# A fused two-layer kernel: one cycle per half pair, three rotating PSUM banks, and VectorE's work in TensorE's order

## What was changed

Each half pair becomes one cycle on TensorE: the scores of the half's last two units; a middle of preparations and layer-1 steps, taken in turn (`MIDDLE`); the scores of the next half's first two units; all four weighted matmul pairs of the half; and where one is due, a round of `y`. The three banks outside scores and sums are given in rotation to everything in the middle and to the `y` rounds (`X_ORDER`), and each user waits for the user three places before it. A `y` round no longer accumulates in its bank; VectorE adds it to `y_sb`. VectorE reads the sums' bank twice and writes the high and low parts directly, where it copied first and split the copy. VectorE and ScalarE go through their work in the order of `MIDDLE`. The tanh results get other buffers, to hold four units and more. In what follows unchanged renamings are left out.

```diff
-TH_SLOTS = 8
-TOGETHER = 2
+HALVES = 2 * PAIRS
...
-L1_STATS_SLOT, L1_ROWS_SLOT = 3, 5
-L1_SLOTS = sorted([2, 7, 9, 10, 13, 15] + [j * 8 + u for j in range(2, 8) for u in (0, 1, 2, 5, 7)] + [28, 44, 60])
-Y_GROUP = [group_of_step(("C", 1) if r == 0 else ("D", r + 1)) + 1 for r in range(ROUNDS)]
...
+L1_IN_HALF = [0, 1, 1, 2, 2, 4, 2, 4, 2, 4, 2, 4, 2, 4, 2, 3]
+assert sum(L1_IN_HALF) == NL
+PREP_IN_HALF = [("pu", "pv", "pj"), ("tu", "tv")]
+PREP_K = {"pu": 1, "pv": 2, "tu": 3, "tv": 4}
+def middle_of(h):
+    at = sum(L1_IN_HALF[:h])
+    steps = L1_STEPS[at:at + L1_IN_HALF[h]]
+    preps = [(kind, h // 2) for kind in PREP_IN_HALF[h % 2]]
+    work = []
+    while steps or preps:
+        work += steps[:1] + preps[:1]
+        steps, preps = steps[1:], preps[1:]
+    if h == L1_AT["norm", 0]:
+        work = [w for w in work if w[0] != "norm"] + [("norm", 0)]
+    return work
+L1_AT = {}
+for _h in range(HALVES):
+    for _s in L1_STEPS[sum(L1_IN_HALF[:_h]):sum(L1_IN_HALF[:_h + 1])]:
+        L1_AT[_s] = _h
+Y_AT = [L1_AT[("C", 1) if r == 0 else ("D", r + 1)] + 1 for r in range(ROUNDS)]
+MIDDLE = [middle_of(h) for h in range(HALVES)]
+X_BANKS = 3
+X_ORDER = []
+for _h in range(HALVES):
+    X_ORDER += MIDDLE[_h] + [("y", r) for r in range(ROUNDS) if Y_AT[r] == _h]
+while len(X_ORDER) % X_BANKS:
+    X_ORDER.append(("none", 0))
+X_AT = {w: n for n, w in enumerate(X_ORDER) if w[0] != "none"}
+def is_prep(work):
+    return work[0] in ("pu", "pv", "pj", "tu", "tv")
+def bank_user_before(work, among):
+    n = X_AT[work]
+    for back in range(X_BANKS, len(X_ORDER) + 1, X_BANKS):
+        user = X_ORDER[(n - back) % len(X_ORDER)]
+        if user[0] != "none" and among(user):
+            return user, back > n
+    assert False, work
...
-        prep_bank, l1_bank, y_bank = bank[5], bank[6], bank[7]
-
-        last_banks = [l1_bank] + bank[0:6]
+        x_banks = bank[5:8]
+
+        last_banks, last_y_bank = [bank[6]] + bank[0:6], bank[7]
+
+        def x_bank(work):
+            return x_banks[X_AT[work] % X_BANKS]
...
-        th_low = take(TH_SLOTS // 2, T)
-        o_s = take(2, T)
+        th_first = [take(4, T), take(4, T)]
+
+
+        def th_of(un):
+
+            half, blk = un // TB, un % TB
+            tiles = th_first[half % 2] if blk < 2 else th_second
+            return tiles[:, blk % 2 * 2:blk % 2 * 2 + 2]
...
             def evac_o(g, j, o, some_before):
 
+                total = sums[:, o, j % 2:j % 2 + 1]
                 dve.wait_ge(s_out, g * 8 + 4 * (o + 1))
                 if some_before:
-                    dve.wait_ge(s_ol, g * 2 - 1 + o)
-                nc.vector.tensor_scalar(o_s[:, o], o_bank[:], sums[:, o, j % 2:j % 2 + 1], None, ALU.add)\
+                    dve.wait_ge(s_pj_full, g)
+                nc.vector.tensor_scalar(o_hl[:, o, 0], o_bank[:], total, None, ALU.add).then_inc(s_oh, 1)
+                dve.wait_ge(s_oh, g * 2 + o + 1)
+                nc.vector.scalar_tensor_tensor(o_hl[:, o, 1], o_bank[:], total, o_hl[:, o, 0], ALU.add, ALU.subtract)\
                   .then_inc(s_oe, 1)
 
-            def parts_of_o(g, o, some_before):
-
-                dve.wait_ge(s_oe, g * 2 + o + 1)
-                if some_before:
-                    dve.wait_ge(s_prep_full, prep_index(g, 0) + 1)
-                nc.vector.tensor_copy(o_hl[:, o, 0], o_s[:, o]).then_inc(s_oh, 1)
-                dve.wait_ge(s_oh, g * 2 + o + 1)
-                nc.vector.tensor_tensor(o_hl[:, o, 1], o_s[:, o], o_hl[:, o, 0], ALU.subtract).then_inc(s_ol, 1)
+            def add_y(r, L):
+
+                bk = x_bank(("y", r))
+                dve.wait_ge(s_y, L * ROUNDS + r + 1)
+                if r == 0:
+                    ins = nc.vector.tensor_copy(y_sb[:], bk[:])
+                else:
+                    dve.wait_ge(s_yadd, L * ROUNDS + r)
+                    ins = nc.vector.tensor_tensor(y_sb[:], bk[:], y_sb[:], ALU.add)
+                ins.then_inc(s_yadd, 1)
...
+                for h in range(HALVES):
+                    j, o = h // 2, h % 2
+                    g = i * PAIRS + j
+                    some_before = second or j
+                    for work in MIDDLE[h]:
+                        if work[0] == "pu":
+                            prep_u(g, g + 1 if some_before else None, (j + 1) % 2)
+                        elif work[0] == "pv":
                             prep_v(g, (j + 1) % 2)
-                        if u == UNITS - 1:
-                            parts_of_o(g, 1, second or j)
-                        if j == PAIRS - 1 and u == 0:
-                            dve.wait_ge(s_prep_full, prep_index(g - 1, 2) + 1)
-                            split_rows(i + 1)
+                        elif work[0] == "pj":
+                            if some_before:
+                                add_g(i, j)
+                        elif not is_prep(work) and second:
+                            l1(work, i - 1, x_bank(work))
+                    if h == HALVES - 3:
+                        dve.wait_ge(s_prep_full, prep_index(g, 2) + 1)
+                        split_rows(i + 1)
+                    if second and h == L1_AT["back", 0]:
+                        l1_statistics(i - 1)
+                        l1_rows(i - 1)
+                    evac_o(g, j, o, some_before)
+                    for r in range(ROUNDS):
+                        if second and Y_AT[r] == h:
+                            add_y(r, i - 1)
...
+                for h in range(HALVES):
+                    j = h // 2
+                    g = i * PAIRS + j
+                    q = g + 1 if second or j else None
+                    tanh_unit(i, h * TB + 2)
+                    tanh_unit(i, h * TB + 3)
+                    for work in MIDDLE[h]:
+                        if work[0] == "pu":
+                            prep_raw(g, 1, u_raw, sums[:, 1], (j + 1) % 2, q, x_bank(work))
+                        elif work[0] == "pv":
+                            prep_raw(g, 2, v_raw, sums[:, 0], (j + 1) % 2, q, x_bank(work))
+                        elif work[0] == "tu":
+                            prep_tok(g, 3, u_tok, (j + 1) % 2, q, x_bank(work))
+                        elif work[0] == "tv":
+                            prep_tok(g, 4, v_tok, (j + 1) % 2, q, x_bank(work))
+                        elif work[0] != "pj" and second:
+                            l1(work, i - 1, x_bank(work))
+                    for ahead in range(h * TB + 4, h * TB + 6):
+                        if h == HALVES - 1:
+                            tanh_unit(i + 1, ahead - PAIRS * UNITS)
+                        else:
+                            tanh_unit(i, ahead)
...
+            def wait_bank(work, i, second):
+                def emptied(user, i):
+                    kind, n = user
+                    g = i * PAIRS + n
+                    if kind == "pj":
+                        pe.wait_ge(s_pj_free, g)
+                    elif is_prep(user):
+                        pe.wait_ge(s_prep_free, prep_index(g, PREP_K[kind]) + 1)
+                    elif kind == "y":
+                        pe.wait_ge(s_yadd, (i - 1) * ROUNDS + n + 1)
+                    else:
+                        wait_emptied(pe, user, i - 1)
+                user, in_batch_before = bank_user_before(work, lambda w: second or is_prep(w) and w != ("pj", 0))
+                if not second and in_batch_before:
+                    return
+                emptied(user, i - 1 if in_batch_before else i)
+                if in_batch_before and not is_prep(user):
+                    user, _ = bank_user_before(work, is_prep)
+                    emptied(user, i - 1)
...
-                for u in range(TOGETHER):
-                    scores(i, u)
-                for j in range(PAIRS):
+                for h in range(HALVES):
+                    j = h // 2
                     g = i * PAIRS + j
-                    for u in range(UNITS):
-                        un = j * UNITS + u
-                        if u % TOGETHER == 0:
-                            for ahead in range(un + TOGETHER, min(un + 2 * TOGETHER, PAIRS * UNITS)):
-                                scores(i, ahead)
-                            for now in range(un, un + TOGETHER):
-                                weighted(i, now, not second)
-                            if second and un // TOGETHER in Y_GROUP:
-                                y_round(Y_GROUP.index(un // TOGETHER), i - 1)
-                        if u == 1 and (second or j):
-                            project(g, j)
-                        if u in (2, 3, 5, 6):
-                            prep(g, {2: 1, 3: 2, 5: 3, 6: 4}[u], (j + 1) % PAIRS, i if j < PAIRS - 1 else i + 1)
-                        if second and un in L1_SLOTS[:NL]:
-                            l1(next(steps), i - 1, [l1_bank])
+                    scores(i, h * TB + 2)
+                    scores(i, h * TB + 3)
+                    for work in MIDDLE[h]:
+                        kind = work[0]
```

(153 more changed lines are left out.)

102 lines of the change are left out of this document (40 added, 62 removed).

## The computation

```python
xn = layernorm(x)                                       # x: 8 batches x 512 tokens x 128
# layer 0, attention: 16 channels c of rank 64
qz_u = xn @ U.T * s ; qz_v = xn @ V.T * s               # s = 0.03125; to (b, c, t, 64)
F   = einsum('bcsr,bctr->bcst', qz_u, qz_v)             # scores
qh  = sigmoid(F)                                        # computed as tanh(F/2)
o_u = einsum('bcst,bctr->bcsr', qh, qz_v)               # weighted sums
o_v = einsum('bcst,bcsr->bctr', qh, qz_u)
G   = (o_u @ U + o_v @ V) * s
x   = x + G + routed_experts(xn)                        # 8 experts with a small attention each
# layer 1: linear attention through running sums over tokens, and a feed-forward
xn = layernorm(x)
k, q = elu(xn@Wk)+1, elu(xn@Wq)+1 ; v = xn@Wv
y  = (products of projections of k, v, summed over tokens, times projections of q)
y  = (y / max(sum(z*q), 1e-6)) @ Wo
x  = x + y + (silu(xn@Wg) * (xn@Wu)) @ Wd
```

## The kernel as it stood

| | before |
|---|---|
| time, median of 3 runs | 1723.36 us (1723.13 to 1723.6) |
| the profiled execution's own time | 1722.63 us |
| its span in the trace | 1719.8 us |
| TensorE busy (matmuls) | 1571.3 us, 91% |
| VectorE busy | 876.7 us, 51% |
| ScalarE busy | 789.4 us, 46% |
| one tanh of a unit, 128x1024 (ScalarE) | 1.02 us, x512 |
| mean granted TensorE clock | 0.98 |

### One profiled run, no edit

One profiled execution on the slowest core, in us unless ns is written; L12 is line 12 of the kernel. 1 busy time (PEld: TensorE's weight loads), 2 busy tenths in 40 slices (PEclk: granted clock), 3 DMA queues, 4 the chain that ended last, 5 costly groups with the idle time before them and its releaser, 6 DMA issues.

```text
span 1719.8 us, 25552 instructions
## 1 busy us (share of the span) xinstructions
PE 1571.3 (91%) x8452; PEld 858.1 (50%) x8452; DVE 876.7 (51%) x1634; ACT 789.4 (46%) x1177; POOL 59.1 (3%) x45
## 2 busy tenths in 40 slices
PE   3798699999999999989999999999998999999977
PEld 1666654444545444554445444544454445544444
DVE  8766833335454454445444544454444544454447
ACT  1245045555544544545454544455444545454431
POOL 5100400000000000000000000000000000000000
PEclk8799899999999999999999999999999999999998
DMA  5012000000000000000000000000000000000000
GB/s 186 1 30 60 6 1 1 1 1 1 1 1 8 2 1 1 1 9 1 1 1 9 1 1 1 9 1 1 1 1 9 1 1 1 8 1 1 1 7 6
DMA packets 19866, 16.03 MB, mean 9 GB/s; under 512 B 1505, under 2 KB 18017, under 8 KB 19585
## 3 DMA queue, kind: packets, MB, share of 16 engines
q1 hardware_dynamic: 19376, 12.17, 2.5%
q0 software_dynamic: 336, 1.97, 0.3%
HBM read 9.94 MB, written 2.10 MB: 7 GB/s over the span
## 4 chain that ended last, share of the span: by engine, by line
issue 86%; PE 6%; DVE 5%; POOL 1%; ACT 1%; DMA 0%; SPq 0%; DVEq 0%; POOLq 0%; ACTq 0%
PE psum L1026 5%; DVE arena L734 0%; DVE arena L574 0%; DMA x_all<-in_x 0%; DVE small L573 0%; DVE upper L509 0%; DVE upper L525 0%; DVE upper L625 0%; DVE arena L740 0%; DVE upper L629 0%; DVE upper L627 0%; DVE upper L623 0%; DVE upper L636 0%; DVE upper L638 0%; ACT arena L862 0%
## 5 line engine op out<-in xcount | busy, mean ns | idle before, releaser
L950 ACT ACTIVATE arena<-psum 128x1024 f32<-128x1024 f32 x256 | 248.0, 1020 | 217.6 <-PE psum L1026 216.8
L1026 PE MATMUL psum<-arena 128*64 128x512 f32 (+2 forms) x1280 | 279.2, 542 | 10.8 <-DVE arena L784 10.8
L862 ACT ACTIVATE arena<-psum 128x512 f32<-128x512 f32 (+4 forms) x235 | 133.1, 585 | 335.3 <-PE psum L1165 186.5
L950 ACT ACTIVATE th_high<-psum 128x1024 f32<-128x1024 f32 x256 | 248.1, 1022 | 58.1 <-PE psum L1026 55.7
L682 DVE TENSOR_SCALAR arena<-psum,sums 128x512 f32<-128x512 f32 x128 | 96.1, 751 | 337.6 <-PE psum L1026 337.3
L1026 PE MATMUL psum<-th_high,arena 128*64 128x512 f32 x1024 | 248.0, 605 | 0.0
L1026 PE MATMUL psum<-u_parts,v_parts 64*128 64x512 f32 x1536 | 214.3, 410 | 16.4 <-ACT arena L950 11.3
L1026 PE MATMUL psum<-v_parts,u_parts 64*128 64x512 f32 (+1 forms) x1568 | 221.0, 408 | 0.0
L1026 PEld LDWEIGHTS psum<-v_parts,u_parts 64*128 64x128 f32 (+1 forms) x1568 | 140.6, 185 | 70.4 <-issue 45.9
L1026 PEld LDWEIGHTS psum<-u_parts,v_parts 64*128 64x128 f32 x1536 | 135.0, 185 | 78.7 <-issue 38.6
L935 ACT ACTIVATE arena<-psum 128x512 f32<-128x512 f32 x130 | 77.7, 598 | 176.3 <-PE psum L1026 125.9
(11 more groups left out here) (181 smaller groups left out, 1706.8 us busy)
## 6 DMA issues: line engine op xcount, KB each, us to landing
x_all<-in_x SPq DMA_DIRECT2D x4, 512.0 KB, 6.5
upper<-in_we SPq DMA_DIRECT2D x8, 256.0 KB, 2.6
arena<-upper SPq DMA_DIRECT2D x16, 128.0 KB, 2.5
out<-x_all SPq DMA_DIRECT2D x8, 256.0 KB, 2.3
arena<-in_e POOLq DMA_DIRECT2D x1, 1216.0 KB, 5.9
arena<-in_wi POOLq DMA_DIRECT2D x1, 576.0 KB, 6.5
uT_w<-in_uT SPq DMA_DIRECT2D x1, 512.0 KB, 6.6
vT_w<-in_vT SPq DMA_DIRECT2D x1, 512.0 KB, 6.1
```

Of the source, the lines that this page charges most:

```text
L862: return nc.scalar.activation(dst, src, ACT.Copy)
L950: nc.scalar.activation(half[:, slot % (TH_SLOTS // 2):slot % (TH_SLOTS // 2) + 2], psum[:, at:at + 2], ACT.Tanh, scale=0.5 * FACTOR_SCALE ...
L1026: return nc.tensor.matmul(out, lhsT, rhs, start=start, stop=stop)
```

## Forecast, written ahead of the run

The prediction took TensorE to bound the loop, so only waits and losses between kinds of matmul could be gained. Its sum was 1723 - 42 + 10 - 26 = 1665 us, with a range of 1635 to 1705.

## Measured

The edit saved 3.7% of the run time.

| | before | after |
|---|---|---|
| time, median | 1723.48 us (1723.13 to 1725.12, 4 runs) | 1659.91 us (1658.38 to 1660.41, 4 runs) |
| span of the profiled execution | 1719.8 us | 1657.5 us |
| TensorE busy | 1571.3 us | 1532.5 us |
| span less TensorE's busy time | 148.5 us | 125.0 us |
| VectorE, ScalarE busy | 876.7, 789.4 us | 858.2, 770.8 us |

The kernel became 63.6 us faster: a ratio of 0.9628, 95% interval 0.9611 to 0.9645. Of the 62.3 us by which the span is shorter, 38.8 us are busy time of TensorE, though it does the same matmuls (8452 recorded before, 8464 after), and 23.5 us are idle time.

A forecast was written before the change was run, and what follows sets the result against it.

The forecast's parts named there:

- 42 us of waits removed: TensorE's waits at the preparation bank, layer 1's low part and a tanh: three quarters gone over the loop, -42 us.
- 10 us of new waits: TensorE at a rotating bank, as five or six middle works follow closely while ScalarE does two tanh: +10 us allowed.
- 26 us saved by fewer changes of matmul shape: TensorE, four shape changes per half pair instead of six: 128 x 2 x 0.10 = 26 us less, an estimate.
- about 0.10 us for each change of shape: Eight weighted matmuls on TensorE: 1.87 us to the next start before another shape, 1.77 before the same; about 0.10 us.
- three quarters of 56 us of waits gone: TensorE's three named waits, 45.9 us in 1,200 us, are 56 us over the loop; three quarters gone, -42 us.
- The three waits that it named: TensorE in 1,200 us: preparation bank 25.5 us, low part of layer 1's rows 10.2 us, a tanh 10.2 us.
- TensorE bounds the loop: In the loop TensorE is busy 190.64 of 200 us; only its waits and losses between kinds of matmul can be gained.
- the wait for the preparation bank and that for the tanh go away: TensorE: three rotating banks remove the 25.5 us bank wait; the scores' 10.2 us tanh gets more time before its bank is wanted.
- the wait for the low part of layer 1's rows stays in part: TensorE's 10.2 us wait in 1,200 us remains partly, as the row's chain over VectorE is as long as before.
- VectorE's fewer copies and its additions of `y`: VectorE loses a copy per half and gains six additions of y per batch, on no long wait either way.
- The way to the other side: TensorE waits every half at a rotating bank VectorE empties after splits: 128 us instead of 10, time 1783 us.

## Afterwards

### Why the prediction held as a whole, and where its terms were off

The forecast was 1665 us with a range of 1635 to 1705; 1659.9 us was measured. It was made of three terms: 42 us of waits removed, 10 us of new waits, 26 us saved by fewer changes of matmul shape. The direction and the mechanisms were right. All three sizes were too small, the first by little, and their errors nearly cancelled: that the sum came within 5 us is luck.

**The main cause is that TensorE no longer stands at the one preparation bank, because three banks rotate among all works outside scores and sums.** In the kernel before, it stood there 25.5 us in a stretch of 1,200 us and 34.2 us in the whole span, for ScalarE's emptying; with rotation that wait left the stretch altogether. With TensorE's old cycle kept (scores, weighted matmuls, other work, twice per half pair) and the banks rotating, the kernel took 1669.5 us against 1723.6 us before, 54.1 of the 63.6 us; TensorE's busy time stayed at 1571 us while its idle time fell from 148.5 to 98.5 us. The other way round, with the new cycle kept and one bank for each kind of work, the kernel took 1932.4 us. So the new arrangement needs the rotation. What the rotation alone would give the kernel before was not measured: the run with the old cycle also has VectorE's new order, its direct split of the sums, its additions of `y` and the layer-1 steps in other places, and of the 38.8 us by which its listed waits in 1,200 us are shorter, 10.2 us are the wait for the low part of layer 1's rows, which is no bank's.

The Trainium skill, Perfetto Trace Analysis, "Matmuls", says that independent groups of matmuls should rotate through different PSUM banks, so that the emptying of one overlaps the next. These runs agree: with the weighted matmuls inside the middle the kernel took 1649.3 us with rotating banks and 1812.2 us with one bank for each kind.

**The new cycle's own part is 9.6 us, and it is the difference of two larger numbers.** It has four changes of matmul shape per half pair where there were six. *The step "about 0.10 us for each change of shape" was too small: it measured 0.16 us.* The row it came from shows only how the block of weighted matmuls ends (1.87 against 1.77 us up to the next start); the matmul that follows a change is late as well (0.33 us instead of 0.24 us up to its neighbour's start), and that was left out. Cutting the weighted matmuls once more, from six changes to eight in a kernel that hardly waits, cost 41.7 us, and all of it came as busy time (1554.0 to 1596.9 us). The same price for the two changes fewer is 42 us, an estimate, where 26 us were written down. The starts give nearly the same: the weighted matmuls of a half take 3.58 us instead of 3.74, and the one middle less saves a late start at either end (0.33 instead of 0.24 us each), together 0.34 us a half or 44 us.

The Trainium skill, TensorEngine Tiling (Array Packing), "Key Properties", says that a change of the tiling mode drains TensorE. The 0.16 us per change fit this; these runs show the time and not the drain.

**The step "three quarters of 56 us of waits gone", -42 us, was nearly right.** The three waits that it named fell from 45.9 to 4.5 us in 1,200 us, nine tenths, or some 50 us over the loop.

**The step "allow 10 us of new waits on a rotating bank" was too small.** In the changed kernel's stretch of 1,200 us the waits that were not there before, or hardly, come to 22.7 us (VectorE's emptying of the k and q rows and of the gate, ScalarE's plain copies), some 27 us over the loop, and more is hidden. They come from the middle in one piece: with two units' weighted matmuls set in its midst these waits vanished and the kernel took 1649.3 us, 10.6 us less than the changed kernel, although it has two changes of shape more. At the estimated 42 us for these changes, the single middle costs some 52 us in waits. The list accounts for about 29 of them (34.6 us in 1,200 against 9.5 in 1,190, times 1,400 / 1,200). The other 23 us are a difference of estimates; by this they lie in busy time, where a late start is covered by the record ahead of it: one that came 0.32 us late has 0.17 us listed. By the price of a change, waits gone and waits new together gave 63.6 - 42 = 22 us, where 42 - 10 = 32 us were forecast.

**Right:** that TensorE bounds the loop and that only waits and changes of shape could be won; that the wait for the preparation bank and that for the tanh go away (25.5 and 10.2 us in 1,200 us to nothing listed); that the wait for the low part of layer 1's rows stays in part (10.2 to 4.5 us); that VectorE's fewer copies and its additions of `y` are on no long wait.

**The way to the other side** that the prediction named, TensorE at a bank whose user VectorE empties only after the splits ahead of it, plays no part: with the splits moved behind the layer-1 steps the kernel took 1660.4 us.

**Open in part:** the kernel with the old cycle and the one with weighted matmuls inside the middle both have six changes of shape and rotating banks, yet took 1669.5 and 1649.3 us. Most of this stands at the end of each batch: there the old cycle loses 2 to 3 us more by the starts, or some 15 to 19 us over seven batches, and much of it is told as busy time. The profile names no releaser for the larger part, so its cause stays open. A smaller part is waiting at a bank: in the old cycle the second preparation follows the first directly and in most places starts 0.88 us after it, where the work behind a first preparation starts 0.70 us after it in the changed kernel. In one such place it starts at 1016.45 us, just after VectorE has emptied the `y` round three places ahead at 1016.40 us.

### What to carry to other kernels

Where the engine in front fills banks in a fixed order and two engines empty them, give all short works one rotation rather than one bank per kind, and then look at how much unrelated work lies between a fill and its bank's next use: a long dense stretch made waits anew here. Grouping matmuls by shape is worth a countable amount per change saved, 0.16 us here; put it against the waits that the grouping makes, and try the order that leaves one block of the weighted matmuls in the middle of the short works, which was the fastest here. On TensorE compare distances between starts, since both the changes of shape and short waits hide in busy time.

### What the runs showed of the hardware

- A change between matmuls over 128 partitions with 64 output rows and matmuls over the whole array costs about 0.16 us, in busy time: 41.7 us for 256 changes. By the starts, the first matmul behind such a change takes 0.09 us more to the next start (0.33 against 0.24 us).
- A short wait of TensorE is listed only in part: one start was 0.32 us late with 0.17 us listed. Over the changed kernel some 20 us may be hidden so, by difference.
- A wait can also stand inside a group's busy time: eight weighted matmuls with no idle time listed took 3.56 us where 1.87 us is usual.
- In the kernel with one bank per kind, behind 3 us in which TensorE was busy for 1.1 us, the granted clock was 0.50 (1.2 GHz), and three matmuls took 1.44 us to the next start instead of 0.80. Its mean from 400 to 1600 us was 0.97, against 1.00 in the changed kernel.
